# Expert results added into the output by accumulating indirect writes, tile by tile

## The diff under test

The residual rows are stored to the output from the sync queue in eight pieces as the attention stage finishes them. The weights are worked out before dispatch, and each routed row carries its token number and its weight. ScalarE multiplies the results of a tile by the weights in the tile's buffer. GpSimd adds them into the output with indirect writes that accumulate; the writes of a tile are issued when those of the tile before have landed. Empty rows carry a row number past the end of the output and are skipped. `expert_out`, the loads of it, the weighted sums and the last stores go away.

```diff
-        expert_out = nc.dram_tensor("expert_out", (2 * B * T + 2 * TILE, D), F32, kind="Internal").ap()
+        out_rows = out.rearrange("b t d -> (b t) d")
@@ sync
+            for n in range(LOADS):
+                sp.wait_ge(x2_done, (n + 1) * XB)
+                sp.dma_start(out[n * XB:(n + 1) * XB].rearrange("b p d -> p b d"),
+                             xs[:, n * XB:(n + 1) * XB, :]).then_inc(x2_out, 16)
...
-            def load_picked(c, u):
...
@@ gpsimd
-            with pool.Fori(0, TILES // 2) as i:
-                for u in range(2):
-                    k = i * 2 + u
-                    pool.wait_ge(row_now_done, k + 1)
-                    pool.wait_ge(y_done, k + 1)
-                    nc.gpsimd.sem_inc(pool_passed)
-                    for s_ in range(SUB):
-                        nc.gpsimd.indirect_dma_start(
-                            out=expert_out, out_offset=bass.IndirectOffsetOnAxis(ap=row_now[:, u, s_:s_ + 1], axis=0),
-                            in_=yb[:, u, s_, :], in_offset=None).then_inc(y_out[u], 16)
+            def add_results(k, u):
+                pool.wait_ge(row_now_done, k + 1)
+                pool.wait_ge(y_weighted, k + 1)
+                if not isinstance(k, int):
+                    pool.wait_ge(y_out[1 - u], (k + u) * 8 * SUB)
+                elif k >= 1:
+                    pool.wait_ge(y_out[1 - u], 16 * SUB * ((k + 1) // 2))
+                nc.gpsimd.sem_inc(pool_passed)
+                for s_ in range(SUB):
+                    nc.gpsimd.indirect_dma_start(
+                        out=out_rows, out_offset=bass.IndirectOffsetOnAxis(ap=row_now[:, u, s_, 0:1], axis=0),
+                        in_=yb[:, u, s_, :], in_offset=None, bounds_check=B * T - 1, oob_is_err=False,
+                        compute_op=ALU.add).then_inc(y_out[u], 16)
+
+            pool.wait_ge(x2_out, 16 * LOADS)
+            for k in range(4):
+                add_results(k, k % 2)
+            with pool.Fori(0, TILES // 2 - 2) as i:
+                for u in range(2):
+                    add_results(i * 2 + (u + 4), u)
@@ scalar, tile_step
+                if has_tile(k, 2):
+                    act.wait_ge(y_done, k - 1)
+                    for s_ in range(SUB):
+                        last = nc.scalar.activation(yb[:, u, s_, :], yb[:, u, s_, :], ACT.Copy,
+                                                    scale=row_now[:, u, s_, 1:2].bitcast(F32))
+                    last.then_inc(y_weighted, 1)
...
-            with act.Fori(0, B // RB) as i:
-                act.wait_ge(res_done, i * RB + RB)
-                act.dma_start(out[bass.ds(i * RB, RB)].rearrange("b p d -> p b d"),
-                              xs[:, bass.ds(i * RB, RB), :]).then_inc(res_out, 16)
-            act.wait_ge(res_out, 16 * (B // RB))
@@ vector: the five operations that make `weight` move from behind dispatch to before it
             def dispatch(b, u):
...
-                nc.vector.tensor_copy(nrow[:, u, :, D].bitcast(I32), result_row[:, b, :]).then_inc(row_done, 1)
+                nc.vector.tensor_copy(nrow[:, u, :, D].bitcast(I32),
+                                      token[:, b:b + 1].broadcast_to([T, 2]) if isinstance(b, int) else
+                                      token[:, bass.ds(b, 1)].broadcast_to([T, 2])).then_inc(row_done, 1)
+                nc.vector.tensor_copy(nrow[:, u, :, D + 1], weight[:, b, :]).then_inc(row_done, 1)
...
-            with dve.Fori(0, B // RB // PICKS) as i:
...
-                            nc.vector.scalar_tensor_tensor(
-                                out=xs[:, b, :], in0=picked[:, u, j, w * D:(w + 1) * D], scalar=weight[:, b, w:w + 1],
-                                in1=xs[:, b, :], op0=ALU.mult, op1=ALU.add).then_inc(done, 1)
```

More of the change, by code:

```diff
@@ L47, in flamingo @@
     ROWS_DEEP = 4
-    RB = 4
-    PICKS = 4
+    RW = D + 2
     O_B1 = F
@@ L57, in flamingo @@
     with es:
-        routed = nc.dram_tensor("routed", (TILES * TILE, D + 1), F32, kind="Internal").ap()
-        expert_out = nc.dram_tensor("expert_out", (2 * B * T + 2 * TILE, D), F32, kind="Internal").ap()
+        routed = nc.dram_tensor("routed", (TILES * TILE, RW), F32, kind="Internal").ap()
+        out_rows = out.rearrange("b t d -> (b t) d")
         def sb(name, shape, dt=F32):
@@ L141, in flamingo @@
         tile_expert = sb("tile_expert", [1, TILES], I32)
[L142 to L145, removed]
+        empty = sb("empty", [128, 2, SUB, RW])
+        token = sb("token", [T, B], I32)
+        row_first = sb("row_first", [128, 2, SUB, 2], I32)
+        row_now = sb("row_now", [128, 2, SUB, 2], I32)
         slot_now = sb("slot_now", [T, ROWS_DEEP, 2], I32)
@@ L156, in part @@
             return view.rearrange("p (a b c) -> p a b c", b=dims[1], c=dims[2])
-        O_XG = max(2 * BUNDLE + 2 * FC * TILE, PICKS * RB * 2 * D)
-        O_YB = O_XG + 2 * SUB * (D + 1)
+        O_XG = 2 * BUNDLE + 2 * FC * TILE
+        O_YB = O_XG + 2 * SUB * RW
         O_NROW = O_YB + 2 * SUB * D
-        late = sb("late", [128, O_NROW + ROWS_DEEP * 2 * (D + 1)])
+        late = sb("late", [128, O_NROW + ROWS_DEEP * 2 * RW])
         v_pairs = late[:, 0:2 * CB * HALF * CT].rearrange("p (u b j c) -> p u b j c", u=2, b=CB, j=HALF)
@@ L164, in flamingo @@
         hT = part(late, 2 * BUNDLE, 2, FC, TILE)
-        picked = part(late, 0, PICKS, RB, 2 * D)
-        xg = part(late, O_XG, 2, SUB, D + 1)
+        xg = part(late, O_XG, 2, SUB, RW)
         yb = part(late, O_YB, 2, SUB, D)
-        nrow = part(late, O_NROW, ROWS_DEEP, 2, D + 1)
+        nrow = part(late, O_NROW, ROWS_DEEP, 2, RW)
         w1_now = sb("w1_now", [128, 2, F], F32R)
@@ L254, in flamingo @@
         y_done = sem("y_done")
+        y_weighted = sem("y_weighted")
+        x2_out = sem("x2_out")
         y_out = [sem(f"y_out{u}") for u in range(2)]
@@ L257, in flamingo @@
         row_now_done = sem("row_now_done")
[L258 to L261, removed]
         block = es.enter_context(nc.Block())
@@ L416, in routing_consts @@
                 if k == 2:
-                    make(nc.gpsimd.iota(result_row[:, :, :], pattern=[[2 * T, B], [1, 2]], base=0,
-                                        channel_multiplier=2))
+                    make(nc.gpsimd.iota(token[:, :], pattern=[[T, B]], base=0, channel_multiplier=1))
                     make(nc.gpsimd.memset(empty[:, :, :, :], 0.0))
                 if k == 3:
-                    make(nc.gpsimd.iota(empty[:, :, :, D].bitcast(I32), pattern=[[TILE, 2], [1, SUB]],
-                                        base=2 * B * T, channel_multiplier=SUB))
+                    make(nc.gpsimd.iota(empty[:, :, :, D].bitcast(I32), pattern=[[0, 2], [0, SUB]],
+                                        base=B * T, channel_multiplier=0))
             def step(k, u, turn):
@@ L473, in _ @@
                     b = i * ROWS_DEEP + u
-                    pool.wait_ge(row_done, b * 3 + 3)
+                    pool.wait_ge(row_done, b * 4 + 4)
                     nc.gpsimd.sem_inc(pool_passed)
@@ L586, in step @@
                                   empty[:, v].rearrange("p s d -> p (s d)").unsqueeze(1).broadcast_to(
-                                      [128, CLEAR, SUB * (D + 1)])).then_inc(cleared, 16)
+                                      [128, CLEAR, SUB * RW])).then_inc(cleared, 16)
             steps(act, step)
@@ L845, in _ @@
             link(nc.vector.tensor_copy(slots[:, :, :], slot_f[:, :, :]))
+            link(nc.vector.tensor_tensor(row_stat[:, :], top[:, :, 0], top[:, :, 1], ALU.add))
+            link(nc.vector.tensor_scalar(row_stat[:, :], row_stat[:, :], 1e-8, None, ALU.add))
+            link(nc.vector.reciprocal(row_stat[:, :], row_stat[:, :]))
+            link(nc.vector.tensor_tensor(weight[:, :, :], top[:, :, 0:2],
+                                         row_stat[:, :].unsqueeze(2).broadcast_to([T, B, 2]), ALU.mult))
+            link(nc.vector.tensor_scalar(weight[:, :, :], weight[:, :, :], gate[:, 1:2], None, ALU.mult))
             def dispatch(b, u):
@@ L868, in _ @@
             nc.vector.tensor_copy(tile_expert[:, :], tile_f[:, :]).then_inc(table_done, 1)
[L871 to L876, removed]
             dve.wait_ge(table_done, 1)
@@ L903, in tile_step @@
                     dve.wait_ge(row_first_done, k - 1)
-                    nc.vector.tensor_copy(row_now[:, u, :], row_first[:, u, :]).then_inc(row_now_done, 1)
+                    nc.vector.tensor_copy(row_now[:, u, :, :], row_first[:, u, :, :]).then_inc(row_now_done, 1)
                     dve.wait_ge(y_ps, k - 1)
@@ L910, in tile_step @@
                         dve.wait_ge(row_now_done, k - 1)
-                    nc.vector.tensor_copy(row_first[:, u, :], xg[:, u, :, D].bitcast(I32)).then_inc(row_first_done, 1)
+                    nc.vector.tensor_copy(row_first[:, u, :, :], xg[:, u, :, D:RW].bitcast(I32)).then_inc(row_first_done, 1)
                     if has_tile(k, 2):
```

## The program it belongs to

```python
x = x + tanh(g_xattn) * xattn(layernorm(x), ctx)          # 16 heads, 77 context rows
xn = layernorm(x)
scores = softmax(xn @ Wg + bg)
top, idx = top_k(scores, 2)
top = top / (top.sum(-1) + 1e-8)
y = sum over the two chosen e of top_e * (gelu(xn @ W1[e] + b1[e]) @ W2[e] + b2[e])
out = x + tanh(g_ffn) * y
```

## Baseline

| item | value |
|---|---|
| median of three runs | 934.6 us (933.78 to 934.64) |
| the profiled execution's own time | 932.02 us |
| its span in the profile | 930.3 us |
| TensorE busy | 648.0 us (70%) |
| VectorE busy | 558.4 us (60%) |
| GpSimd busy | 501.2 us (54%) |
| ScalarE busy | 400.6 us (43%) |
| 144 indirect writes of the results, busy on GpSimd | 142.2 us, 987 ns each |

### Profiler output for the unedited kernel

One profiled execution on the slowest core, in us unless ns is written; L12 is line 12 of the kernel. 1 busy time (PEld: TensorE's weight loads), 2 busy tenths in 40 slices (PEclk: granted clock), 3 DMA queues, 4 the chain that ended last, 5 costly groups with the idle time before them and its releaser, 6 DMA issues.

```text
span 930.3 us, 21972 instructions
## 1 busy us (share of the span) xinstructions
PE 648.0 (70%) x6162; PEld 560.1 (60%) x6162; DVE 558.4 (60%) x1876; ACT 400.6 (43%) x997; POOL 501.2 (54%) x626
## 2 busy tenths in 40 slices
PE   3999999999999999994000000007999999999900
PEld 2777777777777777773000000007999999999900
DVE  4576676666676666765822222244666676766668
ACT  1566566666666666664000000004555555555500
POOL 2555555555555555562077777782555555556510
PEclk9999999999999999997555555557999999999955
DMA  3001110111111292000011111112222222222279
GB/s 93 6 24 39 40 60 8 56 37 60 37 60 37 62 271 66 2 2 2 3 54 51 52 53 51 54 43 58 76 74 79 76 78 74 77 76 79 60 240 313
DMA packets 71586, 62.44 MB, mean 67 GB/s; under 512 B 16514, under 2 KB 65156, under 8 KB 71556
## 3 DMA queue, kind: packets, MB, share of 16 engines
q1 hardware_dynamic: 43680, 30.20, 11.4%
q0 software_dynamic: 8704, 17.91, 6.0%
q10 hardware_dynamic: 19172, 13.98, 4.8%
HBM read 30.46 MB, written 31.60 MB: 67 GB/s over the span
## 4 chain that ended last, share of the span: by engine, by line
PE 60%; issue 15%; DVE 11%; POOL 8%; DMA 2%; DVEq 2%; ACT 1%; POOLq 0%; SPq 0%
PE pair_ps L1134 14%; POOL routed L477 8%; PE s_ps L982 4%; PE s_ps L1123 4%; PE s_ps L1125 4%; PE s_ps L1124 4%; PE s_ps L970 4%; PE pair_ps L992 4%; PE av_ps L1008 3%; PE misc_ps L1074 3%; PE misc_ps L1058 2%; PE misc_ps L1033 2%; PE av_ps L1005 2%; DVE xs L932 2%; PE misc_ps L1040 2%
## 5 line engine op out<-in xcount | busy, mean ns | idle before, releaser
L489 POOL DMA_INDIRECT expert_out<-late,row_now x144 | 142.2, 987 | 117.0 <-DVE late L906 94.0
L477 POOL DMA_INDIRECT routed<-late,slot_now x128 | 127.2, 994 | 68.4 <-issue 36.0
L1110 PE MATMUL misc_ps<-ident,late 128*128 128x128 f32 x144 | 28.3, 279 | 184.5 <-DMA late<-routed 183.5
L430 POOL TENSOR_TENSOR rstd<-mean_var,half_power 128x2 f32 (+1 forms) x69 | 48.3, 700 | 186.9 <-DVE mean_var L708 186.9
L614 ACT ACTIVATE late<-s_ps,late 128x256 f32<-128x256 f32 x288 | 113.0, 475 | 75.7 <-PE s_ps L1125 75.7
L1134 PE MATMUL pair_ps<-late 128*128 128x128 f32 x1152 | 140.0, 275 | 0.0
L1134 PEld LDWEIGHTS pair_ps<-late 128*128 128x128 f32 x1152 | 134.8, 192 | 0.1
L1110 PEld LDWEIGHTS misc_ps<-ident,late 128*128 128x128 f32 x144 | 18.3, 144 | 185.8 <-issue 185.8
L605 ACT ACTIVATE xgT<-misc_ps 128x256 fp32r<-128x256 f32 x72 | 27.7, 385 | 223.6 <-PE misc_ps L1110 223.6
L656 DVE TENSOR_REDUCE mx<-s_ps 128x8 fp32r<-128x616 f32 x128 | 102.2, 798 | 34.0 <-PE s_ps L970 31.4
L533 ACT ACTIVATE pt<-pair_ps 128x512 f32<-128x512 f32 x128 | 76.5, 597 | 65.1 <-PE pair_ps L992 65.0
(11 more groups left out here) (151 smaller groups left out, 1576.2 us busy)
## 6 DMA issues: line engine op xcount, KB each, us to landing
routed<-empty ACTq DMA_DIRECT2D x12, 774.0 KB, 4.6
late<-routed SPq DMA_DIRECT2D x72, 129.0 KB, 2.1
late<-expert_out SPq DMA_DIRECT2D x16, 512.0 KB, 6.0
xs<-in_x SPq DMA_DIRECT2D x8, 512.0 KB, 4.0
arena<-in_L_ffn_W SPq DMA_DIRECT2D x2, 2048.0 KB, 11.2
out_x<-xs ACTq DMA_DIRECT2D x16, 256.0 KB, 6.1
expert_out<-late,row_now POOLq DMA_INDIRECT x144
arena<-in_L_ffn_W SPq DMA_DIRECT2D x4, 512.0 KB, 6.2
```

The source lines that it names most:

```text
L477: nc.gpsimd.indirect_dma_start(out=routed, out_offset=bass.IndirectOffsetOnAxis(ap=slot_now[:, u, c:c + 1], axis=0), in_=nrow[:, u, c, :], ...
L489: nc.gpsimd.indirect_dma_start(out=expert_out, out_offset=bass.IndirectOffsetOnAxis(ap=row_now[:, u, s_:s_ + 1], axis=0), in_=yb[:, u, s_, ...
```

## Expected

GpSimd's serial loop was to pace all 72 tiles: 4.3 us plus 0.6 for accumulation, 4.9 us each, 353 us. From a first issue near 645 us the span ends at 998; 4 us more gives 1002 us, range 945 to 1085.

## On the chip

Run time went up by 16.8%.

With the change the kernel takes 1090.55 us (median of four runs, 1089.22 to 1091.34), against 934.5 us before: a ratio of 1.1683, 95% interval 1.1664 to 1.1703. It is 17% slower.

What follows compares the result with a forecast made beforehand.

Steps and rivals of the forecast that it cites:

- The tail: After the tile stage, 883 to 930.3: 47.30 us of loads, weighted sums and stores with TensorE idle, nearly all removed.
- a loop that hides under TensorE: Strongest opposing case: cheap releases, free accumulation, GpSimd's loop within TensorE's 3.44 us, about 898 us; chance of faster 0.11.
- The loop: GpSimd, tile stage: each tile's writes await the previous tile's landings; 4.3 us plain, likeliest 4.9 accumulating, over TensorE's 3.44.
- first issue to second: GpSimd, within a tile: from issuing the first result write to issuing the second, 1.26 us.
- second issue to landing: GpSimd's writes, within a tile: from issuing the second write to its landing, 2.25 us.
- release to next issue: GpSimd, between tiles: from the release of its wait to the next write's issue, up to 0.8 us.
- the 0.6 us estimated for the accumulation: GpSimd's loop, per tile: an accumulating write must also read its destination; unpriced by any row, estimated at 0.6 us more.

## Afterwards

### Why the prediction was right in direction and too low in size

**Main cause.** The changed kernel takes 1090.55 us instead of 934.5 because GpSimd, before it issues a tile's two accumulating writes, waits until those of the tile before have landed, and this serial loop takes 6.16 us a tile where TensorE had set 3.42. With that wait taken away (each result added into a row of its own, the writes still accumulating) the kernel took 926.13 us.

**The tail.** The prediction said that the stretch of 47 us behind the tile stage would nearly vanish. It did: from the last issue to the end it took 43.9 us before and 4.3 us after. With plain writes and no wait, the kernel took 896.08 us, close to the 898 us that the prediction gave for a loop that hides under TensorE.

**The loop.** The prediction summed first issue to second (1.26 us), second issue to landing (2.25) and release to next issue (0.8) to 4.3 us with plain writes, and concluded that GpSimd would pace all 72 tiles. That held. With plain writes and the wait kept, the links were 1.46, 2.35 and 0.85 us in one tile, 4.70 us a tile over the stage, and the kernel took 984.8 us: slower than before without any addition.

**The step that failed** was the 0.6 us estimated for the accumulation, which no row of the kernel before priced. It measured 1.46 us a tile (6.16 less 4.70). The prediction thought of the landing alone, as an extra read of the destination. The issues grew more: an accumulating write occupied GpSimd for 1.55 us at the least, where a plain one took 0.98, and a tile has two of them in the loop. On average over the stage the second write of a tile began 2.09 us after the first instead of 1.49, and then occupied GpSimd for 1.56 us instead of 1.07; these two make 1.09 of the 1.46 us. From the end of the second issue to the next tile's first, the stretch in which the landing lies, it took only 0.37 us more (2.51 against 2.14). Undersizing the accumulation by 0.86 us cost 61 us over 71 periods, and the plain loop, 0.4 us longer than summed, another 28 us. Together they are the 89 us between 1002 us predicted and 1090.55 measured, and the range, whose top was 1085, was too narrow for a term with no row behind it.

**Not the bounds check.** With the check removed and the addition and the wait kept, the issue still averaged 1704 ns, and the kernel took 1098.58 us. With the check kept and the addition removed it averaged 1117 ns, and the kernel took 984.8 us.

**How the two costs combine.** The wait costs 164 us with accumulating writes (926.13 to 1090.55) and about 89 us with plain ones (896.08 to 984.8). Without the wait the accumulation costs only 30 us (896.08 to 926.13), as its two issues and gaps, 3.82 us a tile, just exceed TensorE's pace. Inside the serial loop what a write grows by is paid in full: there the accumulation costs 106 us (984.8 to 1090.55). The kernels without the wait wrote into rows of their own, and the plain one of them had no bounds check, so these are prices of the pairs as run.

The wait can't simply be dropped while two tiles may hold results of the same token. The Trainium skill, page "DMA: Bandwidth & Descriptors", section "Rules for kernel authors", says that an accumulating transfer reads its destination and writes it later with nothing holding the bytes in between, and asks to wait for the earlier transfer's semaphore. No run here shows a lost addition, since no kernel added into shared rows without the wait. But a tile holds rows of one expert, and a token goes to two different ones, so two tiles of the same expert never share a token. As VectorE refills a tile's buffer only when the writes of the tile two before have landed, only neighbouring tiles could overlap: by the code, the wait is needed only where the expert changes. A kernel that waits there alone was not tried.

### What to carry to other kernels

When a tail is folded into a loop, write out the chain that the new ordering makes, from issue through landing and release to the next issue, and compare it with what paces the loop now: here 6.16 us against 3.42, and a tail of 40 us bought with 194 us. A wait for the transfer just issued exposes its whole latency in every turn: over the 896 us of plain writes without it, accumulating writes cost 30 us when only the buffer's reuse waited for them, and 194 us when the next tile did. For an operation that no row of the trace prices, let the range run to two or three times its estimate, and count it as often as it stands in the loop.

### What the runs showed of the hardware

An accumulating indirect write is cut finer than a plain one. GpSimd's queue had 8704 packets before, for 128 scatters and 144 result writes, 32 each. With accumulation it had 24832; if the scatters still take 32 each, 20736 are left for 144 writes, or 144 each, for 128 rows. Without the addition, and with the bounds check kept, the queue was back at 8704. Skipping rows did not lower the count: with the empty rows written it was 24832 too. Whether the packets are what makes the issue long was not tried.

From a landing to GpSimd's next indirect issue it took 0.85 us with either kind of write, while VectorE started 0.02 us after the same landing (711.87 to 711.89). That is not a slow wake-up. GpSimd's queue, too, went on 0.02 us after the landing, as the chain of waits shows; L478 is the semaphore increment behind the wait, L480 the write itself:

```profile
711.89 0.02 POOLq L478
711.91 0.06 issue
711.97 0.03 POOLq L480
712.00 0.49 issue
```

The time goes by on GpSimd before the write shows as running, and the profile names no wait in it.

An issue stretches beside VectorE's work: the first accumulating issue of a tile took 1.73 to 1.88 us from 675 to 720 us, when VectorE copies weights, and 1.55 us for the last three tiles, beside which VectorE executed nothing. (Those tiles' rows are empty; in the kernel that writes them it was 1.55 us there too.) The Trainium skill, page "SBUF — State Buffer", section "SBUF: two separate sides", says that some VectorE copies lock GpSimd out of a shared port while it writes descriptors. The trace agrees in direction, by 0.2 to 0.3 us; no run separated it from other causes.

An accumulating write lands later when it moves rows. The landing of a second write, 3.2 to 3.3 us in most tiles, was 2.7 us in the changed kernel's last tiles, as its chain of waits shows:

```profile
1067.59 2.70 DMA out_x<-late,row_now
...
1072.99 2.72 DMA out_x<-late,row_now
```

Their rows are all empty and skipped, as the bytes show: the DMA engines moved 0 GB/s while they were written (the last figure of the row).

```profile
1071.00:1076.50 5.50, 0.00 (x0) 0.00 (x0) 0.50 (x2) 0.76 (x3) 3.10 (x2) 0.50 0.03 0
```

It is not the end of the tiles' loads that makes the landing quicker. In the kernel without the bounds check, which writes the empty rows, no tile was loaded at the end either, but the writes moved 22 GB/s and the landing took 3.29 us:

```profile
1084.00:1090.00 6.00, 0.00 (x0) 0.00 (x0) 0.04 (x1) 0.69 (x2) 3.10 (x2) 0.50 0.24 22
```

```profile
1086.14 3.29 DMA added<-late,row_now
```

So of the 3.2 to 3.3 us about 0.5 go with the rows that are added, and an accumulating write that skips all its rows still takes 1.55 us of GpSimd and 2.7 us to its landing.
